# New block seams, smaller clears, weight loads on another queue, and queries of attention B made in half steps

## The diff under test

The clears of the slots become half as large (17 in place of 9) and are issued in steps 1 to 3, six to a step, where it was steps 0 to 2; the loads of w13 come one step later. All blocks end with no_gpsimd_drain=True. The loads of attention B's weights in the first experts block are issued by GpSimd. In attention B the queries of heads 0 to 7 are made in the second half of the step before their scores and those of heads 8 to 15 in the first half of the step itself (one piece, M4, at the end of the step before); T moves from slot 0 to slot 5, and the second buffer of heads 8 to 15 is no longer used.

```diff
--- before.py
+++ after.py
@@ -43,7 +43,7 @@
 
 HB, DK, ROPE, NOPE, VD, KVR, QR = 16, 128, 64, 64, 128, 64, 96
 
-CLEAR_BLOCKS = 16
+CLEAR_BLOCKS = 8
 CLEARS = -(-SLOTS // (P * CLEAR_BLOCKS))
 
 NEG = -1e30
@@ -559,7 +559,7 @@
         p_masked, weighed, u_moved = m.sem("p_masked"), m.sem("weighed"), [m.sem(f"u_moved{c}") for c in range(2)]
         ident = g.const("ident")
         router, route = Router(nc, g, m, ready), Route(nc, g, Memory(nc, ctx, "a_route"), ps_m[:, 0])
-        block = ctx.enter_context(nc.Block())
+        block = ctx.enter_context(nc.Block(no_gpsimd_drain=True))
 
         def free(eng, work):
 
@@ -796,11 +796,12 @@
 
                 if t == 0 and v == 4:
                     load_gates(nc.scalar, g, dram)
-                if 3 <= t <= 6 and v == 3:
-                    e = (t - 3) * 8
+                if 4 <= t <= 7 and v == 3:
+                    e = (t - 4) * 8
                     nc.scalar.dma_start(g.w13[:, e:e + 8], dram["w13"][e:e + 8].rearrange("e (k p) f -> p e k f", p=P)).then_inc(g.w13_loaded, 16)
-                if 0 <= t <= 2 and v in (1, 9, 17):
-                    clear_slots(act, g, zeros, t * 3 + v // 8)
+                n = (t - 1) * 6 + v // 4
+                if 1 <= t <= 3 and v % 4 == 3 and n < CLEARS:
+                    clear_slots(act, g, zeros, n)
 
             def high(b, c):
                 act.wait_ge(rotated_ready, b * 2 + c + 1)
@@ -1094,10 +1095,10 @@
 
     QUAD, GROUPS = 4, HB // 4
     PROBS, TURNED, SMALL, K_RING = 3, 5, 4, 3
-    SLOTS_OF = {0: ("G1", "T"), 1: (None, "M0"), 2: (None, None), 3: ("P", "M1"), 4: ("R0", "M2"), 5: ("R1", "M3"), 6: ("R2", "D"), 7: ("R3", "M4"),
-                8: (None, "M5"), 9: ("R4", "M6"), 10: ("R5", "M7"), 11: ("R6", "X"), 12: ("R7", "L0"), 13: ("L1", None), 14: ("Rt", None), 15: ("G0", None)}
-    BEHIND = {"X": -2, "L0": -2, "L1": -2, "Rt": 1, "G0": 1, "G1": 2, "P": 2, "D": 2}
-    TURNS = {3: 0, 4: 1, 5: 2, 6: 3, 8: 4, 9: 5, 10: 6, 11: 7}
+    SLOTS_OF = {0: ("G1", None), 1: ("R4", None), 2: (None, "M5"), 3: ("P", "M6"), 4: ("R5", "M7"), 5: ("R6", "T"), 6: ("R7", "D"), 7: (None, "M0"),
+                8: (None, "M1"), 9: ("R0", "M2"), 10: ("R1", "M3"), 11: ("R2", "X"), 12: ("R3", "L0"), 13: ("L1", None), 14: ("Rt", None), 15: ("G0", "M4")}
+    BEHIND = {"X": -2, "L0": -2, "L1": -2, "Rt": 1, "G0": 1, "G1": 2, "P": 2, "D": 2, "M5": 0, "M6": 0, "M7": 0, "R4": 0, "R5": 0, "R6": 0, "R7": 0}
+    TURNS = {0: (0, 4), 3: (0, 5), 4: (0, 6), 5: (0, 7), 8: (1, 0), 9: (1, 1), 10: (1, 2), 11: (1, 3)}
     FIRST, LAST = -3, B + 2
 
     def behind(name):
@@ -1121,11 +1122,7 @@
 
     def first_head(n):
 
-        return (n // 2 * QUAD + HB // 2) % HB
-
-    def at(b, h):
-
-        return h if h < HB // 2 else h + b % 2 * HB // 2
+        return n // 2 * QUAD
 
     def group_at(t, v):
 
@@ -1237,9 +1234,9 @@
                 b, h = n // HB, n % HB
                 wait(pe, p_ready, n - 1)
                 if h % QUAD == 0:
-                    read(pe, ("R%d" % ((h - HB // 2) % HB // QUAD * 2 + 1), b))
+                    read(pe, ("R%d" % (h // QUAD * 2 + 1), b))
                 for c in range(2):
-                    last = nc.tensor.matmul(ps_s[:, n % 2, c * T:(c + 1) * T], q_t[:, at(b, h), c], k_t[:, b % 2].rearrange("p c s -> p (c s)"),
+                    last = nc.tensor.matmul(ps_s[:, n % 2, c * T:(c + 1) * T], q_t[:, h, c], k_t[:, b % 2].rearrange("p c s -> p (c s)"),
                                             start=True, stop=True)
                 last.then_inc(s_ready, 1)
 
@@ -1378,7 +1375,7 @@
                     nc.scalar.copy(queries[:, n % 3].rearrange("p h d -> p (h d)"), src).then_inc(left[bank], 1)
                 else:
                     h = first_head(n)
-                    nc.scalar.copy(q_t[:, at(b, h):at(b, h) + QUAD, n % 2], src.rearrange("p (h t) -> p h t", t=P)).then_inc(left[bank], 1)
+                    nc.scalar.copy(q_t[:, h:h + QUAD, n % 2], src.rearrange("p (h t) -> p h t", t=P)).then_inc(left[bank], 1)
 
             def step(t):
                 for v in range(HB):
@@ -1502,8 +1499,8 @@
                         router.add_shared(dve, t - 2, ps_w[:, bank_of["D", t - 2]], left[bank_of["D", t - 2]])
                     if (n := head_at(t, v, 0)) is not None:
                         peaks(n)
-                    if v in TURNS and 0 <= t + 1 < B:
-                        rotate(t + 1, TURNS[v])
+                    if v in TURNS and 0 <= t + TURNS[v][0] < B:
+                        rotate(t + TURNS[v][0], TURNS[v][1])
                     if v == 5 and 0 <= t - 1 < B:
                         add(t - 1)
                     if 0 <= t + 2 < B:
@@ -1654,15 +1651,17 @@
                 wait(act_e, act_ready, j - DEEP + 1)
                 nc.scalar.activation(silu[:, j % DEEP], ps_g[:, j % 2, 0:P], ACT.Silu).then_inc(silu_ready, 1)
 
-            if load_next:
-                load_next(nc.scalar)
             for t in range(BLOCKS + 1):
                 if t < BLOCKS:
                     move_rows(t)
                 if t >= 1:
                     gate_silu(t - 1)
-            if wait_next:
-                wait_next(act_e)
+
+        if load_next:
+            @block.gpsimd
+            def _(pool):
+                load_next(nc.gpsimd)
+                wait_next(pool)
 
         @block.vector
         def _(dve):
```

## What the kernel has to compute

```python
x = L0_attn_a_x                                   # (8, 256, 256)
x = x + attn_a(layernorm(x), Wq, Wk, Wv, Wo)      # 32 heads of 8, 8 key heads, rope, causal
x = x + ffn(layernorm(x), ...)                    # rmsnorm, 32 experts, top 4, one shared expert
x = x + attn_b(layernorm(x), ...)                 # 16 heads of 128, below
x = x + ffn(layernorm(x), ...)

def attn_b(x):
    q = rms_norm(x @ wq_a, q_a_norm_w) @ wq_b     # latent of 96 -> 16 heads of 128 (64 plain, 64 roped)
    c, k_pe = split(x @ wkv_a)                    # latent of 64, rope part of 64
    kv = rms_norm(c, kv_a_norm_w) @ wkv_b         # plain keys and values of 16 heads
    scores = concat(q_nope, rope(q_pe)) @ concat(k_nope, rope(k_pe)).T * SCALE
    return softmax(scores) @ v @ wo
```

## Baseline

| what | value |
|---|---|
| time, median of 3 runs | 1349.42 us (1349.12 to 1350.55) |
| profiled execution, its own time | 1346.96 us |
| its span in the trace | 1345.2 us |
| TensorE matmul busy | 1068.6 us (79%) |
| VectorE busy | 841.3 us (63%) |
| ScalarE busy | 672.2 us (50%) |
| GpSimd busy | 574.0 us (43%) |
| a clear of the slots, most of them | 2048.0 KB, 8.3 us from issue to landing |

### Its profile

The page is one execution under the profiler, slowest core; times in us unless marked ns, Lnnn a source line. Parts: engine busy times, 40 slices in busy tenths (PEclk is TensorE's granted clock), DMA queues, the critical chain, the costliest instruction groups (busy, mean ns, idle before and its releaser), DMA issues. The chain is left out here.

```text
span 1345.2 us, 23817 instructions
## 1 busy us (share of the span) xinstructions
PE 1068.6 (79%) x6796; PEld 792.7 (59%) x6796; DVE 841.3 (63%) x2524; ACT 672.2 (50%) x1891; POOL 574.0 (43%) x709
## 2 busy tenths in 40 slices
PE   4587999999734999957999999999999549999200
PEld 2243555554314999934767777777777339999200
DVE  4455788877433766636777877878665348666333
ACT  2144677767412444425767777677776314444000
POOL 3023457666650000044466677676457320000476
PEclk8678999999956999978999999999999759999655
DMA  3776544441416555411010111111000225555344
GB/s 109 217 228 199 164 118 133 134 152 39 172 63 192 172 167 174 157 55 41 12 33 21 36 44 36 40 41 39 10 24 33 94 74 168 172 170 172 99 124 121
DMA packets 121070, 142.85 MB, mean 106 GB/s; under 512 B 14512, under 2 KB 110640, under 8 KB 119792
## 3 DMA queue, kind: packets, MB, share of 16 engines
q1 hardware_dynamic: 78192, 77.99, 19.5%
q0 software_dynamic: 12288, 33.57, 7.9%
q10 hardware_dynamic: 30464, 29.79, 7.0%
HBM read 76.02 MB, written 65.14 MB: 105 GB/s over the span
## 5 line engine op out<-in xcount | busy, mean ns | idle before, releaser
L1624 PE MATMUL f_experts_ps_g<-f_experts_rows_t,f_experts_stage 128*128 128x128 f32 x1536 | 205.8, 278 | 7.8 <-ACT f_experts_rows_t L1650 7.6
L1624 PEld LDWEIGHTS f_experts_ps_g<-f_experts_rows_t,f_experts_stage 128*128 128x128 f32 x1536 | 189.1, 194 | 9.0 <-ACT f_experts_rows_t L1650 8.0
L1203 POOL TENSOR_SCALAR g_w<-g_w,b_share 128x256 f32<-128x256 f32 x128 | 133.3, 1041 | 115.6 <-DVE b_share L1477 113.7
L1343 ACT ACTIVATE g_w<-b_ps_s,b_peak 128x256 f32<-128x256 f32 x256 | 119.1, 471 | 108.5 <-DVE b_peak L1484 107.5
L946 DVE TENSOR_REDUCE a_row_max<-a_ps_m 128x2 bf16<-128x512 f32 (+1 forms) x192 | 129.7, 684 | 61.5 <-PE a_ps_m L719 60.4
L847 ACT ACTIVATE a_probs<-a_ps_s 128x512 f32<-128x512 f32 x192 | 113.7, 603 | 88.0 <-PE a_ps_s L687 87.6
L1196 POOL DMA_INDIRECT b_got<-results,g_slot_out x64 | 69.0, 1078 | 192.3 <-ACT b_weights_q_scale L1078 179.6
L1737 POOL DMA_INDIRECT store_got<-results,g_slot_out x64 | 63.9, 999 | 183.4 <-PEq L1755 164.2
L654 POOL TENSOR_SCALAR_AFFINE_SELECT a_probs<-a_probs 128x512 f32<-128x512 f32 x128 | 85.6, 676 | 113.8 <-ACT a_probs L847 113.3
L1242 PE MATMUL b_ps_s<-b_k_t,b_weights_q_t 128*128 128x256 f32 x512 | 133.6, 383 | 0.0
L1650 ACT COPY f_experts_rows_t<-f_experts_ps_t 128x256 f32<-128x256 f32 x192 | 71.3, 372 | 122.8 <-PE f_experts_ps_t L1615 89.3
(11 more groups left out here) (290 smaller groups left out, 2390.6 us busy)
## 6 DMA issues: line engine op xcount, KB each, us to landing
f_experts_rows<-slots_in SPq DMA_DIRECT2D x192, 128.0 KB, 2.1
results<-f_experts_res SPq DMA_DIRECT2D x192, 128.0 KB, 1.9
slots_in<-a_zeros ACTq DMA_DIRECT2D x8, 2048.0 KB, 8.3
g_w<-a_scratch SPq DMA_DIRECT2D x48, 192.0 KB
g_w<-in_w ACTq DMA_DIRECT2D x4, 2048.0 KB, 9.3
g_w<-in_w SPq DMA_DIRECT2D x6, 1024.0 KB, 9.7
a_scratch<-a_parts_t SPq DMA_DIRECT2D x8, 512.0 KB, 3.2
a_k_t<-a_scratch SPq DMA_DIRECT2D x72, 32.0 KB
```

The lines of the kernel that those rows point to most:

```text
L1203: nc.gpsimd.tensor_scalar(probs[:, n % PROBS, 0], probs[:, n % PROBS, 0], share[:, n % SMALL, 0:1], None, ALU.mult).then_inc(p_scaled, 1)
L1343: last = nc.scalar.activation(probs[:, n % PROBS, c], ps_s[:, n % 2, c * T:(c + 1) * T], ACT.Exp, bias=peak[:, n % SMALL, c:c + 1], accum_ ...
L1624: last = nc.tensor.matmul(ps_g[:, j % 2, half * P:(half + 1) * P], stage[:, j % STAGES, k, half * INNER:(half + 1) * INNER], rows_t[:, j % ...
```

## Expected

Four places were taken to be bound differently, steady attention steps by TensorE; 6 + 4 + 3 + 3 + 8 + 5 - 4 = 25 us less, 1349.4 to 1324 us, range 1312 to 1336.

## Timing with the edit

Faster: a run takes 1.5% less time than it did.

The changed kernel takes 1329.3 us (1327.59 to 1330.06, four runs) against 1350.0 us of the kernel before, measured beside it, a ratio of 0.9845 with a 95% interval of 0.9828 to 0.9862: 20.7 us less. The kernel before has medians of 1348.2, 1349.4 and 1350.0 us in the three sets of runs of this text, so a difference between medians of two sets can be off by some 2 us.

A forecast was written before the change was run, and what follows sets the result against it.

The forecast's parts named there:

- The clears: Start of attention A: clears half as large, a step later, take 6 us off TensorE's first wait, 4 us off row maxima.
- The drains: Ends of attention A and attention B, behind the scattered stores: without GpSimd's drain, 3 us less at each.
- The weight loads: Start of experts 1: with loads on GpSimd's queue, ScalarE's first copy follows the turned rows, 8 us less.
- The start and the last step of attention B: Attention B: four of eight query pieces leave the prologue, 5 us less, and return in the last step, about 4 more.
- The steady steps: Steady steps of both attentions: bound by TensorE, should hardly move.
- The way that was named as the strongest against the forecast: Attention B's eight steps: queries late at scores or crowding VectorE, 4 us more each, about 1366 us; slower had chance 0.04.

## Afterwards

### Why the time fell as forecast, and attention B did not

The forecast was 1324 us, 25 us less, and 1329.3 us was measured, 20.7 us less. The main cause of the gain is three things outside attention B's steps: the clears (10.5 us), the drains (8.8 us) and the weight loads (8.0 us), each shown by one run. The main cause of what is missing is attention B, which was forecast to gain 1 us and cost about 8: with its schedule of before put back and all else changed, the kernel took 1321.4 us. That the total came within 5 us of the forecast is in part luck, since the drains gave 2.8 us more than was forecast and hid a third of that miss.

- **The clears.** It was forecast that smaller and later clears would take 6 us off TensorE's first wait in attention A and 4 us off the waits for row maxima. Put alone into the kernel before, with the later loads of w13, they took 10.5 us off (1337.6 for 1348.2 us). The sum was right, the split not quite: the first wait fell by 4.0 us (15.2 to 11.2) and the waits for row maxima by 5.4 (14.8 to 9.4). With the clears moved but still 2 MB the kernel gained 5.0 us: the first three steps of attention A became shorter and the fourth longer (41.9 us, against 36.9 us with clears of 1 MB).
- **The drains.** The forecast was: of the 8.2 us from attention A's last scattered store to the next block's first work some 2 us is the landing of that store, and GpSimd's drain at the end of the block is 3 us, there and behind attention B. The reason was right and the size too small. With the drains put back the kernel took 1338.1 us, 8.8 us more; GpSimd's pause between attention A and experts 1 is 7.75 us with the drain and 2.41 us without, and the seam behind attention B is 3.95 us longer with it.
- **The weight loads.** It was forecast that ScalarE's first copy, held up by its own weight loads until 9 us after the rows were turned, would follow them at once, for 8 us. With the loads put back on ScalarE the kernel took 1337.3 us, 8.0 us more. This term was right. The Trainium skill, page "DMA: Bandwidth & Descriptors", section "Issuing engines are not separate DMA queues", says that starting DMAs from several engines saves only the time on the sequencer that starts them, since all run on the same 16 DMA engines. The trace agrees as to what is saved: the last of the eight loads lands 18.7 us after the first is issued before and 18.8 us after, while ScalarE is free of the 15.8 us of issues (406.10 to 421.93). That section of the Trainium skill calls this time usually small beside the transfer; here two issues took 6.50 and 5.36 us, of 14.4 and 8.4 us from issue to landing, and the measurement decides.
- **The start and the last step of attention B.** Of a sequence's eight query matmuls (M) and eight sets of transposes behind them (R), about half leave the start and return in the last step: forecast 5 us less and 4 us more. In the traces the start gains 2.9 us up to the first scores and 4.3 us up to the scores of the first sequence's fifteenth head (672.24 before, 644.29 after), with a new wait of 5.93 us in it, as the first rope stands behind the adds of the next sequence's gathered rows on VectorE; the step with the last sequence's heads is 6.2 us longer (50.8 for 44.6). Its four M at 0.86 us and four R at 0.44 us, each from its start to the next matmul, are 5.2 us of work that it did not have before. In the runs with the drains or the loads put back, which have the same schedule, that step is 4.7 and 5.0 us longer than before; the changed kernel's trace has a dip of the clock in it. The mechanism held; the return was priced a little low.
- **The steady steps: the step that failed.** The forecast said that attention B's steady steps are bound by TensorE and should hardly move. They are bound by TensorE, and they moved: 55.9 us for 54.7, with the same 53.3 us of work. That is 1.1 to 1.3 us in each of six steps, 7.2 us in all. The slots were moved so that T (transposes of the latents) and M0 (the first query matmul) no longer stand ahead of the matmuls with the values in slot 2; TensorE comes there 0.82 us before ScalarE has copied the turned probabilities, a copy that itself now stands behind the copy of R4, and another R waits 0.91 us where one waited 0.49 us. With one piece, M5, moved a slot earlier, ahead of those matmuls, the wait was gone, the step 55.1 us and the kernel 1320.6 us, 8.7 us less, of which the traces account for about 5. The way that was named as the strongest against the forecast was that queries made within the step come late to the scores or crowd VectorE, for 4 us in each step. Its outcome came at a third of that price, but not by its mechanism: in the middle step no scores wait for queries and TensorE does not wait for VectorE; both of its longer waits are for ScalarE's copies. The gains in attention A, which that way left out, came too.

-4.3 + 7.2 + 6.2 and 0.5 us behind the last heads is the 9.6 us by which attention B as a whole is longer in the two traces (500.4 for 490.8 us). By the runs it costs 7.9 us, and in the traces with the drains or the loads put back, which lack the dip of the clock, it is 497.9 and 497.7 us, some 7 us longer than before. The four terms measured by runs are -10.5 - 8.8 - 8.0 + 7.9 = -19.4 us, and 20.7 us were measured. The rest is within the scatter: the last scattered store of attention A lies between 387.8 and 392.1 us in six traces that have the same clears and loads of w13. What the longer wait of the moved R (0.91 us) costs by itself was not tried.

### What to carry to other kernels

A step that is bound by one engine is as long as that engine's work and the waits that its order leaves: moving equal work to another slot can uncover a wait that the work had covered, so for every slot that loses a piece look at what the next instruction waits for and how much earlier it now comes. Work that left the start of this software pipeline came back at its end, 4.3 us less for 4.7 to 6.2 us more, so price both ends before such a move. At a seam, read which engine is the last to let go and which instruction of the next block is held by issues ahead of it in its own stream.

### What the runs showed of the hardware that was not expected

- GpSimd's drain at the end of a block cost 5.3 us behind scattered stores whose semaphores it had already waited for (7.75 us with, 2.41 us without). Between experts 1 and attention B, where GpSimd's last DMA lay some 150 us back, TensorE's pause was 3.9 us with the drain and 4.0 us without.
- The same eight weight loads hold ScalarE for 15.8 us (406.10 to 421.93, two of them for 6.50 and 5.36 us) and GpSimd for 5.9 us (391.22 to 397.12).
- In the changed kernel's step with the last sequence's heads TensorE stood 1.79 us for GpSimd, and the burst behind it took 3.42 us for the usual 1.95; the granted clock of that stretch is a mean of 0.66 of 2.4 GHz, between its two levels, and 1.00 in the stretch ahead of it:

```profile
1010.00:1015.00 5.00, 3.21 (x19) 2.50 (x18) 2.75 (x7) 3.85 (x12) 4.18 (x9) 1.00 0.08 28
1015.00:1020.00 5.00, 5.00 (x25) 2.91 (x25) 0.58 (x3) 2.96 (x11) 4.56 (x6) 0.66 0.15 52
```

  The same wait of 1.79 us in the kernel before was followed by a burst of 1.95 us, so the wait alone does not explain it; why the clock fell here stays open.
